# A transformer block on one core: fronts and QKV projections of all batches in the first stretch, and the attention piece ahead of the expert third in each later slot

### What is the reference?

```python
# ln = layer norm over the last axis, no affine part
h = ln(x)                                   # "front"
qk = (h @ Wqk.T + bqk).reshape(b, n, H, E, 2)   # H = 8 heads, E = 16
v = h @ Wv.T + bv                           # 128 columns
attn = softmax(q @ k.T, -1) / sqrt(128)
x = x + ln((attn @ v) @ Wo.T + bo)
h = ln(x)
top_val, top_idx = top_k(softmax([h, ratio(h)] @ gate_w + gate_b), 2)
moe = sum(top_val[..., i] * expert[top_idx[:, 0, i]](h) for i in range(2))
# expert e: func_e(h @ w1[e] + b1[e]) @ w2[e] + b2[e], func = tanh, gelu, silu
x = x + ln(moe)
```

### What does the change do?

Batches 1 to 3 get their fronts and QKV projections in the first stretch, from slot 4 on: one tile in four slots, and a piece of a projection in 9 of 16 slots. Q, K and V of each batch go to DRAM and are loaded again when that batch's attention starts; the projection weights no longer pass through DRAM. The tiles of the front now use the experts' pair of banks in the first stretch, so maxima and scores of batch 0 use one pair each. In the later stretches the maxima start at slot 2 (38 before), scores at 42 (78), output tiles at 78 (114), and the tail of the attention has a tile in three slots. Residual tiles have eight buffers (four before) and batches 1 to 3 one buffer for y. Of the 48 splits of weights 40 are in the first stretch. On TensorE the attention piece of a slot stands ahead of the expert third.

```diff
-FIRST = 149
+FIRST = 148
...
-BARE = plan(front=range(8), lags=(2, 2, 3, 4), qk={8: 0, 9: 1, 12: 2, 13: 3},
-            v={15: (0, 1), 17: (2, 3), 19: (4, 5), 21: (6, 7)}, maxima=16, join=(48, 80), scores=55,
...
-BESIDE = plan(front=(0, 3, 6, 9, 17, 20, 23, 26), lags=(1, 3, 3, 4), qk={14: 0, 15: 1, 31: 2, 32: 3},
...
+BARE = plan(maxima=15, join=(47, 79), scores=54,
+            heads=(90, 97, 104, 111, 121, 123, 125, 127), hlags=(1, 3, 5, 7),
...
+BESIDE = plan(maxima=2, join=(34, 66), scores=42,
+              heads=(78, 85, 92, 99, 110, 117, 124, 131), hlags=(2, 3, 5, 6),
+              hidden=tuple(146 + 3 * t for t in range(TT)), glags=(2, 3, 5), sums=173, onward=178)
...
+A_STATS = {10 + 4 * f: f for f in range(AHEAD)}
+A_LOAD = moved(A_STATS, -6)
+A_NORM, A_TURN, A_HIGH, A_LOW = (moved(A_STATS, by) for by in (2, 3, 4, 5))
+A_PIECE = {27 + 16 * h + 4 * m + i: (3 * h + m, i) for h in range(AHEAD // 4) for m in range(3) for i in range(3)}
+A_EVAC = {27 + 16 * h + 4 * m + 3: 3 * h + m for h in range(AHEAD // 4) for m in range(3)}
...
-SPLIT_SLOT = {(9 + 17 * n // 5 if n < 24 else 91 + 7 * (n - 24) if n < 31 else FIRST + 2 + 11 * (n - 31) // 5): n
-              for n in range(NSPLIT)}
+SPLIT_SLOT = {(10 + 5 * n // 2 if n < 40 else FIRST + 2 + 3 * (n - 40)): n for n in range(NSPLIT)}
...
-    def max_bank(b, i):
-        return PAIR[0] if b or i % 2 else EXPERT[0]
-
-    def score_bank(b, i):
-        return EXPERT[0] if b == 0 and i >= PAIRS // 2 and i % 2 else S_BANK
...
+    def front_bank(b, t):
+        return EXPERT[0] if b else PAIR[t % 2]
...
+        def load_v(b):
+            sp.wait_ge(va_stored, b * 16)
+            sp.wait_ge(pv_done, b * 32)
+            sp.dma_start(v32[:], scr["v"][b]).then_inc(v_landed, 16)
...
+        def ahead_piece(j, i):
+            h, m = of_ahead(j)
+            src = xta[h % 2]
...
+            products = [(a, w, c) for a, w in THREE for c in range(DC)]
+            if m < 2:
+                a, w = THREE[i]
+                for c in range(DC):
+                    last = pe.matmul(ps[:, OT_BANK, :], wqkv[:, w, c, m * HD:(m + 1) * HD], src[a][:, c, :],
+                                     start=i == 0 and c == 0, stop=i == 2 and c == DC - 1)
+            else:
+                for u in ((0,), (1, 2), (3,))[i]:
+                    for n, (a, w, c) in enumerate(products):
+                        last = pe.matmul(ps[:, OT_BANK, u * HD:(u + 1) * HD], src[a][:, c, u * P:(u + 1) * P],
+                                         wqkv[:, w, c, 2 * HD:3 * HD], start=n == 0, stop=n == len(products) - 1)
+            if i == 2:
+                last.then_inc(a_mm, 1)
...
-            if b and i:
+            if i:
                 pe.wait_ge(max_free, b * MAXIMA + i)
-            elif i >= 2:
-                pe.wait_ge(max_free, i - 1)
+            elif b:
+                pe.wait_ge(y_done, b * TT)
+            else:
+                pe.wait_ge(front_lo, TT)
...
+        for K in range(NSLOT):
+            b, k, s = attention_slot(K)
+            if b is not None:
+                attention(b, k, s)
+            g, third = divmod(K - FIRST, 3)
+            if 0 <= g < NB * GROUPS:
+                expert_third(g, third)
```

More of the change, by code:

```diff
@@ L79, in moved, with plan @@
     return {k + by: n for k, n in table.items()}
[L82 to L86, removed]
+def plan(maxima, join, scores, heads, hlags, hidden, glags, sums, onward):
     tail = {k: t for t, k in enumerate(heads)}
@@ L89, in plan @@
     return Plan(
[L90 to L94, removed]
@@ L103 @@
-BESIDE = plan(front=(0, 3, 6, 9, 17, 20, 23, 26), lags=(1, 3, 3, 4), qk={14: 0, 15: 1, 31: 2, 32: 3},
-              v={16: (0, 1), 17: (2, 3), 33: (4, 5), 34: (6, 7)}, maxima=38, join=(70, 102), scores=78,
-              heads=(114, 121, 128, 135, 150, 154, 158, 162), hlags=(2, 3, 5, 6),
-              hidden=(146, 150, 154, 158, 162, 166, 170, 174), glags=(2, 3, 5), sums=180, onward=185)
+        maxima={maxima + i: i for i in range(MAXIMA)}, join={k: n for n, k in enumerate(join)},
+        scores={scores + i: i for i in range(PAIRS)}, values={scores + 2 * i + 2: i for i in range(STEPS)},
@@ new lines, in plan @@
+        copy={scores + 16 * u + 16: u for u in range(4)}, heads=tail, project=moved(tail, hlags[0]),
+        y_evac=moved(tail, hlags[1]), y_norm=moved(tail, hlags[2]), x1=moved(tail, hlags[3]), hnorm=hid,
+        hturn=moved(hid, glags[0]), hsplit=moved(hid, glags[1]), gate=moved(hid, glags[2]), sums=sums, onward=onward)
+BARE = plan(maxima=15, join=(47, 79), scores=54,
+            heads=(90, 97, 104, 111, 121, 123, 125, 127), hlags=(1, 3, 5, 7),
+            hidden=(119, 121, 123, 125, 130, 132, 134, 136), glags=(1, 3, 5), sums=142, onward=147)
@@ L235, in program @@
     split_saved = [sem(f"split_saved{i}") for i in range(RING)]
-    x0_landed = [sem(f"x0_landed{i}") for i in range(TT)]
-    xa_landed = [sem(f"xa_landed{i}") for i in range(3)]
+    x_landed = [sem(f"x_landed{i}") for i in range(TT)]
     stat_ready = {kind: sem(f"stat_ready_{kind}") for kind in KINDS}
@@ L246, in program @@
     front_lo = sem("front_lo")
-    wqkv_in = sem("wqkv_in")
+    a_mm = sem("a_mm")
+    a_qk32 = sem("a_qk32")
+    a_split = sem("a_split")
+    a_stored = [sem(f"a_stored{i}") for i in range(2)]
+    va_ready = sem("va_ready")
+    va_done = sem("va_done")
+    va_stored = sem("va_stored")
+    v_landed = sem("v_landed")
     qk_mm = sem("qk_mm")
@@ L269, in program @@
     wo_in = sem("wo_in")
-    xres_landed = [sem(f"xres_landed{i}") for i in range(4)]
+    xres_landed = [sem(f"xres_landed{i}") for i in range(TT)]
     oo_done = sem("oo_done")
@@ L277, in program @@
     x1_done = sem("x1_done")
-    x1_stored = [sem(f"x1_stored{i}") for i in range(4)]
+    x1_stored = [sem(f"x1_stored{i}") for i in range(TT)]
     tail_norm = sem("tail_norm")
@@ L340, in oo_bank, with y_buf, mt_bank, x_half @@
         return PAIR[0] if t < 4 else O_BANK
-    def y_buf(t):
-        return y_a if t < 4 or t % 2 == 0 else y_b
-    def max_bank(b, i):
-        return PAIR[0] if b or i % 2 else EXPERT[0]
-    def score_bank(b, i):
-        return EXPERT[0] if b == 0 and i >= PAIRS // 2 and i % 2 else S_BANK
[L351 to L358, removed]
+    def y_buf(b, t):
+        return y_b0 if b == 0 and t > 4 and t % 2 else y_a
+    def mt_bank(b, qh):
+        return (MT_BANK if qh == 0 else EXPERT[0]) if b == 0 else (O_BANK, OT_BANK)[qh]
+    def x_half(half):
+        return xt0 if half else xt
+    def front_bank(b, t):
+        return EXPERT[0] if b else PAIR[t % 2]
+    def state_tiles(b):
+        return xn if b else xn0
+    def of_ahead(j):
+        return j // 3, j % 3
     def split_from(n):
@@ L397, in store_qk, with store_ahead @@
                                  ).then_inc(qk_stored[half], 16)
+        def store_ahead(j):
+            h, m = of_ahead(j)
+            if m < 2:
+                sp.wait_ge(a_split, 2 * h + m + 1)
+                cols = slice(h % 2 * BANK, (h % 2 + 1) * BANK)
+                for i in range(2):
+                    sp.dma_start(scr["qk"][h // 2 + 1, m, i, :, cols], qkas[:, 2 * m + i, :]
+                                 ).then_inc(a_stored[m], 16)
+            elif h % 2:
+                sp.wait_ge(va_done, h + 1)
+                sp.dma_start(scr["v"][h // 2 + 1], va[:]).then_inc(va_stored, 16)
@@ L437, in load_residual @@
         def load_residual(b, t):
[L438 to L443, removed]
+            if t >= 4:
+                sp.wait_ge(pv_done, (b + 1) * 32)
+            elif b == 0:
+                sp.wait_ge(v_mm, TT)
+            if b and t < 4:
+                sp.wait_ge(tail_norm, (b - 1) * TT + t + 1)
+                sp.wait_ge(x1_stored[t], b * 16)
+            sp.dma_start(xres[:, t, :], x_v[b, t]).then_inc(xres_landed[t], 16)
         def store_x1(b, t):
             sp.wait_ge(x1_done, b * TT + t + 1)
-            sp.dma_start(x1_v[b, t], xres[:, t % 4, :]).then_inc(x1_stored[t % 4], 16)
+            sp.dma_start(x1_v[b, t], xres[:, t, :]).then_inc(x1_stored[t], 16)
         def load_split(n):
@@ L475, in load_unit @@
                 sp.wait_ge(l2_mm, job * HALF_JOB)
+            elif layer == 0:
+                for m in range(2):
+                    sp.wait_ge(a_stored[m], AHEAD // 4 * 32)
+                sp.wait_ge(va_stored, (NB - 1) * 16)
             if job == 0:
@@ L507, in load_x1b @@
                 sp.wait_ge(evac_done, (2 * b + 1) * HALF_JOB)
-            for i in range(4):
-                sp.wait_ge(x1_stored[i], (b + 1) * 32)
+            sp.wait_ge(x1_stored[t], (b + 1) * 16)
             sp.dma_start(x1b[:], x1_v[b, t]).then_inc(x1b_landed, 16)
@@ L552, in _ @@
                     load_residual(b, s.scores[k] // 4 - 3)
+                if s.heads.get(k, 0) >= 4:
+                    load_residual(b, s.heads[k])
                 if k - 1 in s.x1:
                     store_x1(b, s.x1[k - 1])
-                if s.hturn.get(k, TT) < 4:
```

(207 more changed lines are left out.)

240 lines of the change are left out of this document (118 added, 122 removed).

### What does the profiler show before the change?

One profiled execution on the slowest core, in us unless ns is written; L12 is line 12 of the kernel. 1 busy time (PEld: TensorE's weight loads), 2 busy tenths in 40 slices (PEclk: granted clock), 3 DMA queues, 4 the chain that ended last, 5 costly groups with the idle time before them and its releaser, 6 DMA issues.

```text
span 2120.1 us, 26756 instructions
## 1 busy us (share of the span) xinstructions
PE 1956.9 (92%) x10928; PEld 843.1 (40%) x10928; DVE 946.7 (45%) x1417; ACT 762.8 (36%) x900; POOL 485.9 (23%) x580
## 2 busy tenths in 40 slices
PE   5756659999998999999999999999999999999998
PEld 3311334433232454543333455543333454444443
DVE  6863554476412355347523355447623363122122
ACT  4046632212577543220355543220345552220211
POOL 5495647500001242000001252000001252000013
PEclk8779869999999999999999999999999999999999
DMA  5683466521212346221231346320231254212323
GB/s 174 239 294 112 167 215 236 173 121 61 91 61 81 108 158 230 94 85 41 79 122 60 110 149 230 124 85 31 80 130 40 102 178 146 113 60 80 124 84 131
DMA packets 93142, 264.86 MB, mean 125 GB/s; under 512 B 11088, under 2 KB 47184, under 8 KB 84304
## 3 DMA queue, kind: packets, MB, share of 16 engines
q1 hardware_dynamic: 93008, 263.06, 34.7%
HBM read 181.10 MB, written 81.92 MB: 124 GB/s over the span
## 4 chain that ended last, share of the span: by engine, by line
PE 79%; DVE 6%; ACT 6%; POOL 4%; issue 3%; DMA 1%; SPq 1%; POOLq 0%; ACTq 0%; DVEq 0%
PE ps L888 29%; PE ps L899 29%; PE ps L789 5%; PE ps L718 4%; PE ps L774 3%; PE ps L748 3%; ACT p L984 2%; PE ps L731 2%; PE ps L823 1%; POOL xres L632 1%; PE ps L701 1%; PE ps L838 1%; POOL wso L649 1%; ACT L984 1%; ACT L1029 1%
## 5 line engine op out<-in xcount | busy, mean ns | idle before, releaser
L888 PE MATMUL ps<-ht,wring 128*128 128x512 f16 x3072 | 709.0, 383 | 10.4 <-DMA wring<-scr_w 10.4
L899 PE MATMUL ps<-wring,hid 128*128 128x512 f16 x3072 | 700.8, 380 | 0.0
L888 PEld LDWEIGHTS ps<-ht,wring 128*128 128x128 f16 x3072 | 291.3, 99 | 404.4 <-issue 91.7
L899 PEld LDWEIGHTS ps<-wring,hid 128*128 128x128 f16 x3072 | 288.0, 98 | 367.8 <-issue 54.5
L1174 DVE TENSOR_REDUCE mpart<-ps 128x2 f32<-128x1024 f32 x256 | 309.8, 1225 | 183.9 <-PE ps L748 183.2
L984 ACT ACTIVATE p<-ps 128x1024 f32<-128x1024 f32 x256 | 261.0, 1023 | 310.5 <-PE ps L774 310.2
L1301 DVE TENSOR_TENSOR hid<-act,hid 128x512 f16<-128x512 f32 x128 | 98.0, 766 | 448.3 <-ACT hid L1030 448.3
L1029 ACT ACTIVATE act<-ps,b 128x512 f32<-128x512 f32 x128 | 87.7, 685 | 306.6 <-PE ps L888 306.3
L619 POOL TENSOR_TENSOR vare_y<-mv_y,eps 128x1 f32<-128x1 f32 x32 | 6.1, 190 | 806.2 <-DVE mv_y L1126 806.2
L1320 DVE SCALAR_TENSOR_TENSOR zt<-ps,tvs,zt 128x512 f32<-128x512 f32 x128 | 95.4, 745 | 181.0 <-PE ps L899 181.0
L789 PE MATMUL ps<-p,v 128*32 128x512 f32 x1024 | 141.4, 625 | 12.2 <-ACT p L984 12.2
(11 more groups left out here) (132 smaller groups left out, 1584.0 us busy)
## 6 DMA issues: line engine op xcount, KB each, us to landing
wring<-scr_w SPq DMA_DIRECT2D x64, 1024.0 KB, 5.9
scr_w<-wso SPq DMA_DIRECT2D x36, 512.0 KB, 4.9
xa<-in_x SPq DMA_DIRECT2D x32, 512.0 KB, 5.6
xres<-in_x SPq DMA_DIRECT2D x32, 512.0 KB, 4.4
scr_x<-xres SPq DMA_DIRECT2D x32, 512.0 KB, 2.6
scr_z<-zt SPq DMA_DIRECT2D x32, 512.0 KB, 2.6
zt<-scr_z SPq DMA_DIRECT2D x32, 512.0 KB, 4.2
x1b<-scr_x SPq DMA_DIRECT2D x32, 512.0 KB, 3.8
```

Source lines behind the costliest of these rows:

```text
L888: last = pe.matmul(dst, wring[:, slot, c, w, f % 2 * P:(f % 2 + 1) * P], ht[a][:, c, half * BANK:(half + 1) * BANK], start=third == 0 and ...
L899: last = pe.matmul(dst, hid[a][:, c, t * P:(t + 1) * P], wring[:, 2 * dh:2 * dh + 2, c, w, :], start=c == 0 and i == 0, stop=c == DC - 1 a ...
```

### How long did it take before?

| | us |
|---|---|
| median of three runs | 2125.48 (2123.47 to 2126.18) |
| the profiled execution, its span in the trace | 2122.1, 2120.1 |
| TensorE matmul busy | 1956.9 (92% of the span) |
| VectorE, ScalarE, GpSimd busy | 946.7, 762.8, 485.9 |
| expert matmuls (both layers), TensorE | 709.0 and 700.8 |
| first stretch | 0 to 295 |
| stretches of the four batches' experts | 295 to 815, to 1298, to 1779, to the end |

### What happened to the run time?

The kernel now needs 2.2% more time.

The changed kernel takes 2171.03 us (median of four runs, 2166.8 to 2172.99) against 2124.47 us for the kernel before on the same chip: a ratio of 1.0216, 95% interval 1.0198 to 1.0234. It is slower by 2.2%; the forecast was 2069 us, in 2025 to 2118 us.

What follows compares the result with a forecast made beforehand. TensorE was taken to set the pace in the three stretches beside experts. Removing 65 + 41 + 41 = 147 us there and adding 91 us in the first stretch gave 2125 - 147 + 91 = 2069 us, range 2025 to 2118 us.

Steps and rivals of the forecast that it cites:

- took the order as neutral: Later slots on TensorE: attention piece ahead of the third costs nothing, as a third covers the exponential's wait either way.
- 65, 41 and 41 us: Three stretches beside experts: each shortens by about the 41.1 us of TensorE work leaving it, with 65 us allowed for the first.
- fronts behind the last weight splits: First stretch beside an expert (520 us, 28 us without TensorE work): fronts no longer queue beside weight splits; 65 us allowed.
- 91 were allowed: First stretch, 70 to 240 us: some 104 slots go from 1.63 to 2.5 us each, 91 us more.
- strongest way to a slower kernel: First stretch: unbuffered chain plus GpSimd's splits make slots 3.1 us, 155 us growth, about 2133 us; slower had chance 0.12.
- part of the moved work would fall into TensorE's idle time: Stretch before 295 us: TensorE has room for the moved work, being busy 69 of 116 us between 70 and 186 us.
- the lost double buffer: First batch's maxima and scores lose the second PSUM banks; a maximum's matmul waits for the reduction before it, 1.226 us.

### Why was the prediction wrong?

**The order of attention piece and expert third is what makes the kernel slower.** With that order alone put back, the changed kernel took 2112.0 us instead of 2171.0, 0.6% under the 2127.4 us of the kernel before, measured beside it. The step that failed is that the prediction took the order as neutral, since the wait for an exponential is covered by an expert third (a third of a group of 24 matmuls) either way. For the exponential that held: TensorE waited 1.4 us for it in the second later stretch. The prediction left out the other wait, that of a slot's maximum (a matmul whose products VectorE reduces to row maxima) for the reduction of the maximum before it. ScalarE and VectorE work through their slots in order, and they had the hidden tile of an expert group (what layer 1 of the expert gives to layer 2) ahead of the exponential or reduction of a slot. That tile needs 1.4 us on ScalarE and 0.7 us on VectorE after the group's last third. With a third ahead of the slot's maximum, this chain ran under that third. With the maximum first, the maximum's reduction stood behind the chain, started 1.6 us after its own input had landed, and TensorE waited 1.07 us for it, once in three slots beside layer 1: 15.6 of the 19 us that TensorE sat idle in the second later stretch. One experiment shows that it is this: with the order kept and the hidden tile taken up one slot later on ScalarE and VectorE, those waits fell to 3.0 us and the kernel took 2113.6 us. Another shows that the order costs without any moved work: with the order alone changed in the kernel before, it took 2162.0 us (ratio 1.0172). There most maxima stand beside layer 2, and their waits are only 4.9 of the 12 us by which the second later stretch grew; the rest lies in other waits, 3.2 us of them of the expert gate's matmuls, and in 3 us more of TensorE's busy time.

The Trainium skill's page "PSUM — Partial Sum Buffer", section "Engine vs sequencer instructions", says that the queues of ScalarE, VectorE and GpSimd are strictly first in, first out. The trace agrees: the reduction's input was there at 946.3 us, and it started at 947.95 us, behind the low part of the hidden tile.

**The saving in the later stretches was sized well.** The forecast was 65, 41 and 41 us for the work that leaves them. With the third first they shrank from 520, 483 and 481 us to 444, 441 and 441: 76, 42 and 40 us. In the first of them TensorE's busy time fell by 51 us and its idle time by 25 us (28.4 to 3.1); that the idle time came from fronts behind the last weight splits, as the forecast had it, no run isolates. In the changed kernel the order took 23, 19 and 19 us of that away.

**The first stretch grew by 148 us where 91 were allowed.** The forecast let each of some 104 slots, those between 70 and 240 us, take 2.5 us instead of 1.63. If all the growth is put on them, they took (170 + 148) / 104 = 3.1 us, the pace that the prediction had named only for its strongest way to a slower kernel. The step that failed is that part of the moved work would fall into TensorE's idle time. TensorE's busy time in the first stretch rose by 132 us (175.7 to 307.5), and its idle time did not fall but rose from 119 to 136 us. Without the ahead work it was 151 us: the lost banks, the nine more weight splits and the new slot plan opened 32 us of idle time, and the ahead work, 117 us of TensorE's time, filled only 16. Two terms are shown. Taking the second pair of banks from batch 0's maxima, scores and tail transposes in the kernel before, with no work moved, made the stretch 39 us longer (295.3 to 334.1 us), while the maxima's waits for the reduction grew by 40 us (18.5 to 58.9): the lost double buffer that the prediction named, and here it is sized. The ahead work added 101 us (342.0 us without it, 442.8 with it). Only 31 us of these 101 went when nearly all of its projection matmuls were left out; the other 70 us stayed with the few that were kept, loads, statistics, transposes, evacuations and splits. TensorE has its part in these 70 us: with the projections cut it was still busy for 58 us longer than without any ahead work (248.4 against 190.8), with 38 us of transposes of the moved fronts and 24 us of kept projections, at a lower clock. What else of them is due to VectorE, which in the changed kernel is busy for 77 us more from 70 us to the stretch's end (206 against 129), to ScalarE and to GpSimd was not separated; this cause stays open.

**The sum, with its terms as measured**: 148 us more in the first stretch where 91 were forecast, 158 us less in the later ones by the moved work where 147 were, and 61 us back by the order where nothing was: 51 us more between the profiled executions. The order and the first stretch (57 us over its forecast) share the miss about equally. Without the order's part the change was worth 0.6%, 15 us between the medians, and not the 56 us of the forecast.

### What carries over to other kernels?

When two pieces of one engine's slot are exchanged, redo the lags of the other engines: a consumer that stands behind a late result in its own queue makes the first engine wait, although the distance between the pieces on that engine is the same. Before moving work into idle time, ask what ends the idle time and whether the move takes the buffer that kept it short; here the buffer alone was worth 39 us in the kernel before. A move between two stretches pays only by the difference of what the two charge for it: 158 us saved in one place cost 148 us in the other.

### What did the runs show that was not expected?

Taking TensorE work out of the first stretch slowed what stayed. With the ahead projections cut to a token (one of eight matmuls of a QK piece, one of 24 of a V tile; one run) the granted clock from 70 us to the stretch's end was 0.69, with all of them 0.84, and 0.74 in the kernel before (means over the stretch, as shares of 2.4 GHz; the clock's two levels are 2.4 and 1.2 GHz). The same matmuls took longer: a mean of 521 ns instead of 436 for those of the maxima, 375 instead of 304 for the transposes of the moved fronts. The matmuls that left were busy for some 100 us in the changed kernel (7/8 of the 76.6 us of QK pieces and 23/24 of the 35.2 us of V tiles), but TensorE's busy time fell by only 59 us.
